# Transposing token rows on TensorE instead of by DMA, in the router and in the expert FFN of an AdaLN transformer block

**Trace summary.** The page is one execution under the profiler, slowest core; times in us unless marked ns, Lnnn a source line. Parts: engine busy times, 40 slices in busy tenths (PEclk is TensorE's granted clock), DMA queues, the critical chain, the costliest instruction groups (busy, mean ns, idle before and its releaser), DMA issues. The chain is left out here.

```text
span 1228.3 us, 25392 instructions
## 1 busy us (share of the span) xinstructions
PE 1105.6 (90%) x9560; PEld 723.5 (59%) x9560; DVE 766.9 (62%) x1673; ACT 666.4 (54%) x1866; POOL 504.5 (41%) x558
## 2 busy tenths in 40 slices
PE   4799999999999999999999761299999999999996
PEld 2355565655655655656656541067758577675865
DVE  6366567586586586675775834266756667565754
ACT  4377646566476476475664620265653747446361
POOL 2134344554464265345544640334352334424242
PEclk9799999999999999999999976599999999999998
DMA  9641000100100011000001211464462525624000
GB/s 301 160 161 54 2 18 19 36 26 20 45 18 28 27 19 35 19 18 31 19 21 45 66 47 35 136 101 118 93 117 101 83 100 102 166 100 90 21 20 9
DMA packets 123543, 80.59 MB, mean 66 GB/s; under 512 B 87072, under 2 KB 114852, under 8 KB 123296
## 3 DMA queue, kind: packets, MB, share of 16 engines
q1 hardware_dynamic: 112672, 57.45, 18.3%
q0 software_dynamic: 10752, 21.54, 6.6%
HBM read 38.44 MB, written 33.78 MB: 59 GB/s over the span
## 5 line engine op out<-in xcount | busy, mean ns | idle before, releaser
L1148 PE MATMUL up<-xT,w 128*128 128x512 f16 (+1 forms) x1152 | 213.0, 345 | 33.1 <-DVE w L1226 27.5
L1206 ACT ACTIVATE hid<-up,b1T 128x512 f16<-128x512 f32 (+1 forms) x192 | 122.1, 636 | 184.0 <-PE up L1148 173.5
L1163 PE MATMUL down<-w,hid 128*128 128x256 f16 x1920 | 212.2, 273 | 0.0
L957 POOL TENSOR_SCALAR_AFFINE_SELECT probT_split<-probT 128x512 f32<-128x512 f32 x128 | 97.8, 764 | 253.2 <-ACT probT L679 252.0
L1163 PEld LDWEIGHTS down<-w,hid 128*128 128x128 f16 x1920 | 187.8, 98 | 23.5
L476 PE MATMUL gen<-hT,big 128*128 128x512 f16 x768 | 185.8, 381 | 6.9 <-POOL hT L948 3.9
L1148 PEld LDWEIGHTS up<-xT,w 128*128 128x128 f16 x1152 | 112.7, 98 | 129.0 <-DVE w L1226 27.6
L671 ACT ACTIVATE prob<-score,negmax 128x128 f32<-128x128 f32 x512 | 180.3, 372 | 1.9 <-DVE negmax L778 1.9
L1234 DVE TENSOR_TENSOR hid<-hid 128x512 f16<-128x512 f32 (+1 forms) x192 | 115.2, 606 | 98.3 <-ACT hid L1208 61.0
L1111 POOL DMA_INDIRECT out<-y,tail x80 | 80.7, 1009 | 225.0 <-DVE y L1263 212.3
L773 DVE COPY_PREDICATED score<-above,score 128x512 f32<-128x512 int32 x128 | 88.3, 690 | 88.8 <-PE score L510 88.3
(11 more groups left out here) (127 smaller groups left out, 1487.7 us busy)
## 6 DMA issues: line engine op xcount, KB each, us to landing
big<-in_L_ffn_W SPq DMA_DIRECT2D x16, 1024.0 KB
slot_inputs<-empty_row SPq DMA_DIRECT2D x80, 129.5 KB, 2.4
out<-x SPq DMA_DIRECT2D x8, 512.0 KB, 2.9
x<-in_L_attn_x SPq DMA_DIRECT2D x1, 3584.0 KB, 23.5
q<-in_L_attn_Wqkv SPq DMA_DIRECT2D x2, 1024.0 KB, 7.7
k<-in_L_wmod SPq DMA_DIRECT2D x1, 1536.0 KB, 6.5
kept<-out,tail POOLq DMA_INDIRECT x80
out<-y,tail POOLq DMA_INDIRECT x80
```

The costliest lines, as they stand in the source:

```text
L957: pool.affine_select(out=probT_split[:, h % 2, :, 1], in_=probT[:, h % 2], pattern=[[0, TILES], [1, P]], compare_op=ALU.is_ge, fill=zero, ...
L1148: mm = pe.matmul(bank[:, 0:size], w1[:, par, kd, a, ft * P:(ft + 1) * P], xT[:, par, b * KD + kd, lo:lo + size], start=(i == 0), stop=(i = ...
L1163: mm = pe.matmul(down[n][:, s, :], hid[:, ft, a, t * P:(t + 1) * P], w2[:, par, ft, b, :], start=(i == 0), stop=(i == 3 * FT - 1))
L1206: act.activation(hid[:, ft, 0, lo:lo + size], up[ft % 4][:, 0:size], ACT.Relu, scale=1 / W_SCALE, bias=bias).then_inc(hid_hi, 1)
```

**Old kernel.**

| what | before |
|---|---|
| median of 3 runs | 1230.21 us (1230.03 to 1231.79) |
| the profiled execution | 1230.03 us, span 1228.3 us |
| TensorE matmul busy | 1105.6 us, 90% |
| VectorE busy | 766.9 us, 62% |
| ScalarE busy | 666.4 us, 54% |
| GpSimd busy | 504.5 us, 41% |
| hardware DMA queue q1 | 112672 packets, 57.45 MB, 18.3% of 16 engines' span |
| mean granted TensorE clock | 0.963 of full speed |

**Task.**

```python
h = _layernorm(x, axis=-1) * (1 + ca) + sa
x = x + ga * _L0_attn_ref(h, L0_attn_Wqkv, L0_attn_Wout)
h = _layernorm(x, axis=-1) * (1 + cb) + sb
x = x + gb * _L0_ffn_ref(h, ...)

def _L0_ffn_ref(h, gate_w, gate_b, W1, b1, W2, b2):
    ...
    logits = x @ gate_w.T + gate_b
    probs = jax.nn.softmax(logits, axis=-1)
    topk_prob, topk_idx = jax.lax.top_k(probs, K)
    for c in range(K):
        ...
        xbuf = jnp.zeros((n_slots, Dm), x.dtype).at[buf_idx].set(x, mode='drop')
        xb = xbuf.reshape(E, CAP, Dm)
        hmid = jax.nn.relu(jnp.einsum('ecd,edf->ecf', xb, W1) + b1[:, None, :])
        yb = jnp.einsum('ecf,efd->ecd', hmid, W2) + b2[:, None, :]
        ytok = yb.reshape(n_slots, Dm)[jnp.clip(buf_idx, 0, n_slots - 1)]
        y = y + ytok * (prb * keep.astype(prb.dtype))[:, None]
```

**Modification.** Both transposing DMAs are replaced by TensorE transposes against the f16 identity. In the router 16 transposes per chunk (4 token tiles, high and low parts, two feature blocks) go at step 10 into the two `gen` banks, and two ScalarE copies move them to `h2T`; the logits move from step 12 to 11, and the softmax and exponentials from step 13 to 12. In the FFN the whole rows of 1036 bytes, 1280 of them for each expert, are loaded untransposed into `rows` (which takes the place of `tail`, the token numbers and gates); TensorE makes 40 transposes per expert in five groups of 8 through two new PSUM tiles `tp`, and VectorE copies each group to `xT`. Those of expert e + 1 stand between the last `go_down` groups of expert e, those of expert 0 at the start of the stage. The load of the rows no longer waits for the last `go_up` of the expert before; that wait is now one of VectorE's copies. Nothing else differs: the other reads of `tail` become reads of `rows`, and the transposes, copies and logits of the last chunk's router stand after the last chunk as before.

```diff
-            route_groups = [("logits",), ("counts",)]
+            route_groups = [("h2T", 0), ("h2T", 1), ("logits",), ("counts",)]
...
-                        names += {12: route_groups[0:1], 15: route_groups[1:2]}.get(i, [])
+                        names += {10: route_groups[0:2], 11: route_groups[2:3], 15: route_groups[3:4]}.get(i, [])
...
-                        sp.wait_ge(r_pack, c + 1)
-                        if c > 0:
-                            sp.wait_ge(r_soft, 11 * (c - 1) + 3)
-                        for s in range(TILES):
-                            sp.dma_start(h2T[:].rearrange("p a k n -> p (a k) n")[:, :, s * P:(s + 1) * P].bitcast(U16),
-                                         packed[:, s, 0:2 * D].bitcast(U16), transpose=True).then_inc(turned, 16)
...
+                    def route_transposes(c):
+                        pe.wait_ge(r_pack, c)
+                        for part in range(2):
+                            dst, full = claim(c, ("h2T", part))
+                            half = dst[:].bitcast(F16)
+                            for kd in range(KD):
+                                for s in range(TILES):
+                                    at = part * D + kd * P
+                                    mm = pe.transpose(half[:, kd * CHUNK + s * P:kd * CHUNK + (s + 1) * P], packed[:, s, at:at + P], ident16[:])
+                            mm.then_inc(full, 1)
+
                     def route_logits(c):
-                        pe.wait_ge(turned, 16 * TILES * c)
+                        for kd in range(KD):
+                            bank, before = group(c, ("h2T", kd))
+                            pe.wait_ge(gen_free[bank], before + 1)
...
-                            if not first and i == 12:
+                            if not first and i == 10:
+                                route_transposes(c)
+                            if not first and i == 11:
...
+                    def route_h2T(c):
+                        for kd in range(KD):
+                            bank, before = group(c, ("h2T", kd))
+                            act.wait_ge(gen_full[bank], before + 1)
+                            act.activation(h2T[:, kd].rearrange("p k n -> p (k n)"), gen[bank][:].bitcast(F16), ACT.Copy)\
+                               .then_inc(gen_free[bank], 1)
...
-                            if not first and i == 13:
+                            if not first and i == 12:
                                 route_exp(c)
...
+                            if not first and i == 10:
+                                route_h2T(c)
...
-            tail = sb("tail", [P, 2, ST, ROW - 2 * D], F16)
+            rows = sb("rows", [P, 2, ST, ROW], F16)
...
+            tp = [ps(f"tp{i}", [P, 2 * KD, 2, P], F16) for i in range(2)]
...
-                            sp.wait_ge(up_full, UG * e)
-                        if e == 0:
-                            for n, (lo, size) in enumerate(NPART):
-                                sp.dma_start(xT[:, par, :, lo:lo + size].bitcast(U16), xbuf[lo:lo + size, 0:2 * D], transpose=True)\
-                                  .then_inc(xT_first[n], 16)
-                        else:
-                            sp.dma_start(xT[:, par].bitcast(U16), xbuf[e * ST * P:(e + 1) * ST * P, 0:2 * D], transpose=True)\
-                              .then_inc(xT_loaded[par], 16)
-                        sp.dma_start(tail[:, par].bitcast(U16), rowv[e, :, :, 2 * D:ROW]).then_inc(rows_loaded[par], 16)
+                        sp.dma_start(rows[:, par].bitcast(U16), rowv[bass.ds(e, 1)].rearrange("e p t d -> (e p) t d")).then_inc(rows_loaded[par], 16)
...
+                    def row_transposes(e, par, groups):
+                        pe.wait_ge(rows_loaded[par], 8 * (e - par) + 16)
+                        for g in groups:
+                            n = (par * DG + g) % 2
+                            pe.wait_ge(xT_ready, DG * e + g + 1)
+                            for s in range(2):
+                                for m in range(2 * KD):
+                                    mm = pe.transpose(tp[n][:, m, s, :], rows[:, par, 2 * g + s, m * P:(m + 1) * P], ident16[:])
+                            mm.then_inc(xT_full, 1)
...
-                            pe.wait_ge(xT_first[n], 16)
-                        elif n == 0:
-                            pe.wait_ge(xT_loaded[par], 16 * ((e + 1) // 2))
+                        pe.wait_ge(xT_ready, 2 + DG * e + (lo + size) // (2 * P))
...
                         go_down(e, par, 2)
+                        if not last:
+                            row_transposes(e + 1, 1 - par, (0, 1))
                         go_down(e, par, 3)
+                        if not last:
+                            row_transposes(e + 1, 1 - par, (2, 3))
                         go_down(e, par, 4)
+                        if not last:
+                            row_transposes(e + 1, 1 - par, (4,))
...
+                    row_transposes(0, 0, range(DG))
...
+                    def copy_xT(e, par, groups):
+                        for g in groups:
+                            n = (par * DG + g) % 2
+                            dve.wait_ge(xT_full, DG * (e + 1) + g + 1)
+                            if g == 0 and (not isinstance(e, int) or e > 0):
+                                dve.wait_ge(up_full, UG * e)
+                            dve.tensor_copy(xT[:, par, :, 2 * g * P:2 * (g + 1) * P],
+                                            tp[n][:].rearrange("p m s q -> p m (s q)")).then_inc(xT_ready, 1)
...
                         finish(e, par, 2)
+                        if not last:
+                            copy_xT(e + 1, 1 - par, (0, 1))
                         finish(e, par, 3)
+                        if not last:
+                            copy_xT(e + 1, 1 - par, (2, 3))
                         finish(e, par, 4)
+                        if not last:
+                            copy_xT(e + 1, 1 - par, (4,))
...
+                    copy_xT(0, 0, range(DG))
```

More of the change, by code:

```diff
@@ L404, in build @@
                                  "r_h2", "r_pack_hi", "r_pack"))
-            r_soft, r_exp, r_count, r_send, sent, turned = (
-                sem(n) for n in ("r_soft", "r_exp", "r_count", "r_send", "sent", "turned"))
+            r_soft, r_exp, r_count, r_send, sent = (sem(n) for n in ("r_soft", "r_exp", "r_count", "r_send", "sent"))
             def batch(c):
@@ L627, in _ @@
                     chunk(NC - 1, False, True)
+                    route_transposes(NC)
                     route_logits(NC)
@@ L738, in _ @@
                     route_pack(NC)
+                    route_h2T(NC)
                     route_exp(NC)
@@ L1029, in build @@
             down = [ps(f"down{i}", [P, 2, D], F32) for i in range(2)]
+            tp = [ps(f"tp{i}", [P, 2 * KD, 2, P], F16) for i in range(2)]
             b2_loaded = sem("b2_loaded")
-            TAIL_TOKEN, TAIL_GATES = slice(0, 2), slice(2, 2 + 2 * K)
             rows_loaded = [sem(f"rows_loaded{i}") for i in range(2)]
[L1034 to L1037, removed]
+            (w_hi, w_lo, xT_full, xT_ready, up_full, up_out, hid_hi, hid_ready, down_full,
+             y_ready) = (sem(n) for n in ("w_hi", "w_lo", "xT_full", "xT_ready", "up_full",
                                           "up_out", "hid_hi", "hid_ready", "down_full", "y_ready"))
@@ L1101, in read_kept @@
                                 out=kept[:, g, s, :], out_offset=None, in_=out_rows,
-                                in_offset=bass.IndirectOffsetOnAxis(ap=tail[:, par, t, TAIL_TOKEN].bitcast(U32), axis=0),
+                                in_offset=bass.IndirectOffsetOnAxis(ap=rows[:, par, t, TOKEN].bitcast(U32), axis=0),
                                 bounds_check=last_token, oob_is_err=False).then_inc(kept_read[g], 16)
@@ L1112, in send_on @@
                                 out=out_rows,
-                                out_offset=bass.IndirectOffsetOnAxis(ap=tail[:, par, t, TAIL_TOKEN].bitcast(U32), axis=0),
+                                out_offset=bass.IndirectOffsetOnAxis(ap=rows[:, par, t, TOKEN].bitcast(U32), axis=0),
                                 in_=y32[:, n, s, :], in_offset=None, bounds_check=last_token, oob_is_err=False)\
@@ L1174, in expert @@
                         go_down(e, par, 2)
+                        if not last:
+                            row_transposes(e + 1, 1 - par, (0, 1))
                         go_down(e, par, 3)
+                        if not last:
+                            row_transposes(e + 1, 1 - par, (2, 3))
                         go_down(e, par, 4)
+                        if not last:
+                            row_transposes(e + 1, 1 - par, (4,))
                     pe.sem_inc(down_full, DG)
+                    pe.sem_inc(xT_full, DG)
                     pe.sem_inc(up_full, UG)
+                    row_transposes(0, 0, range(DG))
                     for e in range(E):
@@ L1238, in later_batch @@
```

(11 more changed lines are left out.)

**Forecast.** The prediction took TensorE to bound the FFN from 808 us and to be 97% busy in attention. It summed 1230.2 + 16 (FFN) + 8 (attention), net about zero between stages, to 1254 us, range 1243 to 1264.

**Outcome.** The kernel now needs 0.96% more time.

The change makes the kernel slower: 1242.07 us, median of 4 runs (1241.98 to 1242.58), beside 1230.12 us for the kernel before (4 runs, 1227.95 to 1231.79). The ratio is 1.0096, with an interval of 1.0084 to 1.0108. The direction was forecast; the size was not: +12 us and not +24.

A forecast was written before the change was run, and what follows sets the result against it.

The forecast's parts named there:

- +16 us: FFN loop: 40 TensorE transposes per expert at 55 to 60 ns cost 2.3 us, seven times, on the path.
- The copies of the loop: FFN loop: VectorE's five more copies per expert, about 1.16 us each, fit into its idle time.
- the transposing DMAs run in the shadow of TensorE, so taking them away frees nothing: FFN: the transposing DMAs are hidden behind back-to-back up and down matmuls; removing them gains nothing on the path.
- the case for the other side: Without transposing DMAs the gaps vanish, transposes sink into idle time, attention's end gains 6 us: about 1226 us; faster 0.04.
- 1.2 us a chunk, +8 us: Attention, seven chunks: 0.9 us of transposes plus some 0.7 us bank stall each, part disappearing in existing waits.
- net about zero: Between the stages: -3.5 us on the way to the logits against +2.5 to +3.5 us before the first up matmul.
- forecast -3.5 us: Last pack to logits: transposes and two copies need about 3 us, where the DMA way goes from 752.7 to 759.14.
- forecast 2.5 to 3.5: FFN start: two copies now follow the splits before the first up matmul, a loss of 2.5 to 3.5 us.
- TensorE alone on the path from 808 us on: FFN to its last group: the chain of waits is up and down matmuls back to back, with three short gaps.

**Why the prediction was wrong in size: the transposes of the FFN were priced right, what the change gives back was not.**

**The main cause: TensorE is the path in the FFN, and 280 transposes on it cost 15.6 us.** The whole change made the kernel 12 us slower (1242.07 us against 1230.12); the rest was given back elsewhere. This step, +16 us in the forecast of +24, was right. With the transposes of experts 1 to 7 left out of the changed kernel it took 1227.22 us instead of 1242.07, and the period of an expert fell from 54.39 to 52.16 us: 2.23 us for 40 transposes, 56 ns each. I had forecast 2.3 us from half the time of a 256-column matmul. The Trainium skill says in "TensorE: Matmul & The Clock Gate", section "Part 4: PE-mode transpose", that such a transpose writes to PSUM and needs a copy after, and gives about 390 ns for one alone and 275 ns within a kernel. Here the record of one has 219 ns, but 16 in a row cost 0.89 us, and that rate is what the path pays. The copies of the loop did stay off the path, as I had said.

**The step whose mechanism failed: "the transposing DMAs run in the shadow of TensorE, so taking them away frees nothing".** It freed 4.3 us in the profiled executions, and some 2 us in the typical one. From the first `go_down` of expert 0 to that of expert 7 the kernel before took 369.38 us, where seven periods without a gap are 365.12 us; without transposing DMAs every period was free of gaps. With only the load turned back to a transposing DMA and a separate load of the rows' tails, in a kernel that needs neither TensorE's transposes nor this DMA's result, the stretch grew from 365.12 to 366.87 us and the median time by 2.2 us (1227.22 to 1229.40). I had seen three gaps and put their vanishing only into the case for the other side, with the reason that transposing DMAs slow instruction fetches and indirect DMAs. That the gaps vanish was right. What the trace shows is this, ScalarE in expert 5 (counted from 0) of the kernel before, where it empties the PSUM banks `up` into `hid`:

```profile
1071.41 0.71 ACT L1208 ACTIVATE hid<-up,b1T 128x512 f32<-128x512 f32 x1
1073.35 0.69 ACT L1206 ACTIVATE hid<-up,b1T 128x512 f16<-128x512 f32 x1 [1.23 <-PE up L1148]
...
1077.61 0.69 ACT L1206 ACTIVATE hid<-up,b1T 128x512 f16<-128x512 f32 x1 [3.00 <-PE up L1148]
1078.20 0.68 ACT L1208 ACTIVATE hid<-up,b1T 128x512 f32<-128x512 f32 x1
```

and TensorE at the same time:

```profile
1059.63 17.00 PE L1148 MATMUL up<-xT,w 128*128 128x512 f16 x78
1078.93 1.47 PE L1148 MATMUL up<-xT,w 128*128 128x512 f16 x6 [2.31 <-issue]
```

ScalarE waits for TensorE twice, 1.23 and 3.00 us, while TensorE's own rows run on without a break until 1076.63 us; then TensorE waits, for the four `up` banks are full and ScalarE empties the one it needs at 1078.88. The page calls this wait "issue". By TensorE's rows a group of six matmuls ended every 1.30 us, at 1071.45, 1072.74, 1074.04, 1075.33 and 1076.63. The semaphore events of the trace, of which one is missing here, have the increments that tell ScalarE of them at 1073.32, at 1077.59 and three between 1079.07 and 1079.22 us. So what came late was the signal of the finished matmuls. Instruction fetches were not on their way meanwhile: these are all the DMA queues that moved a packet from 1068 to 1073 us (packets, MB, share of 16 engines),

```profile
q1 hardware_dynamic: 2596, 0.54, 67.5%
q0 software_dynamic: 176, 0.52, 53.4%
```

and from 1073 to 1079 us:

```profile
q0 software_dynamic: 303, 0.79, 45.0%
q1 hardware_dynamic: 825, 0.01, 8.1%
```

Neither is there a fetch in the 10 us up to the other two gaps. The packets of the transposing DMA end at 1072.2 us and those of the tails at 1073.6, so the second wait of ScalarE lies behind both; only the indirect DMAs of GpSimd (q0) still ran, as they do in every kernel.

Late signals are there without transposing DMAs too, and the waits shorter. The same place with the transposes of experts 1 to 7 left out:

```profile
1074.17 1.12 ACT L1211 ACTIVATE w<-big 128x1024 f16<-128x1024 f32 x1
...
1077.21 0.69 ACT L1224 ACTIVATE hid<-up,b1T 128x512 f16<-128x512 f32 x1 [1.92 <-PE up L1164]
...
1078.69 0.69 ACT L1224 ACTIVATE hid<-up,b1T 128x512 f16<-128x512 f32 x1 [0.21 <-PE up L1164]
```

At 2.1 us the four banks still cover it, at 4.2 us they don't. Summed over such waits in the `go_up` stretches of all experts, ScalarE waited 24.6 us before, 18.2 us with the transposing DMA back and 16.2 us without it. What the DMA queue of these loads moves differs. In the 17 us from 1057 us on, before:

```profile
q1 hardware_dynamic: 6448, 1.33, 43.8%
```

and with plain loads of the same rows and no TensorE transposes:

```profile
q1 hardware_dynamic: 1296, 1.33, 24.8%
```

The same 1.33 MB come in 1296 packets and not 6448. How this makes the signal of a finished matmul late, whether the transposing DMA or the small packets of the tails do it, and what makes the shorter waits, stays open.

**Attention: "1.2 us a chunk, +8 us" was +3.5 us, the term that was mis-sized by most.** TensorE is 97% busy in this stage, and the forecast let the router's 16 transposes a chunk and the wait behind them lengthen it by nearly their full price. Both costs came as priced: about 0.9 us for the transposes, and 0.67 us of waiting for the bank that ScalarE copies out. Far more was absorbed than I allowed for. TensorE's waits by line, waited for, us, times, longest, before (`pv` are the matmuls of the weighted values):

```profile
PE pv L542 <- DVE attn L799: 9.9, 10, 3.0
PE pv L542 <- POOL probT_split L957: 3.8, 6, 0.7
```

after:

```profile
PE pv L535 <- DVE attn L818: 5.2, 3, 2.4
PE gen L469 <- ACT h2T L705: 4.0, 6, 0.7
PE pv L535 <- POOL probT_split L976: 1.2, 1, 1.2
```

These waits of `pv` for VectorE and GpSimd shrank by 7.3 us; its largest, 12.2 us for another step of GpSimd, is the same in both. Of some 6.3 us of transposes and 4.0 us of new waiting 3.5 us were left, 0.5 us a chunk. Small waits in a stage that is 97% busy can be room for new work just ahead of them. How much of the 7.3 us is that, and how much comes of the logits and the router's softmax standing one step earlier, no run separates.

**Between the stages: "net about zero" was -3.6 us.** The way from the last pack to the logits fell from 6.4 to 3.2 us, forecast -3.5 us. The first up matmul of the FFN came 4.62 us later in the span, 3.3 us of it made in the FFN, forecast 2.5 to 3.5. The part that the forecast put at nothing lies behind it: the first 96 up matmuls take 24.90 us before and 21.08 us after. Nine of them ran at half clock (1.2 GHz, granted 0.50) before, 0.43 instead of 0.22 us, which is 1.9 us, and two waits for ScalarE of the kind above (1.25 and 0.63 us) are another 1.9 us. The forecast had TensorE alone on the path from 808 us on; by the chain of waits it is alone from 810.9 us, behind these two. After, one or two were slow and there was no such wait: the transposes of expert 0, 16 in 1.89 us at half clock, used up most of the slow time. An attempt to show the clock's part by itself, with 24 unused transposes ahead of the first up matmuls of the kernel before, left six slow ones instead of nine and no wait for ScalarE, so that this part is read from the two traces and not proved. It varies from run to run: with the start of the FFN as in the changed kernel, but the transposing DMA back for the later experts, seven were slow.

The sum: of 24 us forecast, 4.3 us were given back by the gaps, 4.5 us were overestimated in attention, 3.6 us were missed between the stages and 0.4 us of the 16 were too much; 0.85 us at the start of the span went the other way. That leaves the 12 us measured. With the FFN half alone the kernel took 1241.67 us; with the router half alone it took 1228.19 us, no different from before (ratio 0.9988, 0.9971 to 1.0005).

**What to carry to other kernels.**

Where TensorE runs without a break, as in this FFN, a DMA transpose off the path is cheaper than TensorE's own, even at only 56 ns for 128 columns: its gaps cost 0.8 to 4.3 us, the transposes 15.6. Where TensorE waits for the result anyway, as between the last pack and the logits, its own transpose wins (3.2 us against 6.4). Don't write off small gaps of the bottleneck as noise of the code: look at which engine frees its banks late and what loads run at that time, since they may be what a change gives back. Compare the periods of a loop between traces; they showed 2.23 us an expert, where single runs of the kernel before differed by up to 7.5 us.

**What was not expected of the hardware.**

The copies from PSUM took 0.68 us on VectorE for 128x1024 f16 out of f16, where I had reckoned with the 1.16 us of a split of the same size out of f32 in SBUF, and 1.02 us on ScalarE. The Trainium skill, "VectorE: DVE Perf Modes", section "Why PSUM operands drop a tier", allows two results a cycle at most for an operand in PSUM and one for f32; 1024 elements in 0.68 us, 1.5 a nanosecond where the split makes 0.9, agree with the faster of the two.

The kernels with transposing DMAs in the FFN scatter more: the 25 runs of before span 7.5 us (1225.5 to 1233.0), those with this DMA put back into the kernel without TensorE's transposes 6.0 us, the same without it 2.3 us, and the changed kernel's 13 executions on record 1.4 us (1241.19 to 1242.58). The gaps in the loop, 0.8 to 4.3 us by the trace, are a part of that.
